# Two normalised channel-product layers on 8 cores: the identity matrix made by VectorE, ten adds by DMA in place of thirteen, weights ahead of x, and a new order of the work

**Trace summary.** The page is one execution under the profiler, slowest core; times in us unless marked ns, Lnnn a source line. Parts: engine busy times, 40 slices in busy tenths (PEclk is TensorE's granted clock), DMA queues, the critical chain, the costliest instruction groups (busy, mean ns, idle before and its releaser), DMA issues.

```text
span 136.0 us, 2162 instructions; the slowest of 8 cores (133.1 to 136.0 us)
## 1 busy us (share of the span) xinstructions
PE 106.4 (78%) x584; PEld 64.9 (48%) x584; DVE 96.1 (71%) x243; ACT 74.6 (55%) x198; POOL 70.4 (52%) x149
## 2 busy tenths in 40 slices
PE   5930069943999799999999999999999999975000
PEld 4710066721446254666556565675474567642000
DVE  1064001146877499989999999999999999899600
ACT  3040004503848999989999898937357863520000
POOL 5000000051900769669449793998796995893000
PEclk9998556998559999999999999999999999999955
DMA  3999999999400026464762539836799998999993
GB/s 92 225 281 277 338 328 328 317 351 329 182 5 2 2 58 115 173 116 116 209 152 108 107 71 203 322 65 122 235 184 203 323 339 160 276 211 255 403 386 147
DMA packets 6987, 27.60 MB, mean 203 GB/s; under 512 B 832, under 2 KB 832, under 8 KB 6976
## 3 DMA queue, kind: packets, MB, share of 16 engines
q1 hardware_dynamic: 5040, 19.79, 41.5%
q0 software_dynamic: 1936, 7.68, 29.8%
HBM read 10.36 MB, written 9.44 MB: 146 GB/s over the span
## 4 chain that ended last, share of the span: by engine, by line
PE 47%; issue 24%; DVE 14%; POOL 7%; ACT 1%; DVEq 0%; POOLq 0%
PE z_ps L462 32%; PE rows_ps L446 9%; POOL s_wide L384 7%; DVE z_ps L569 5%; PE z_ps L469 4%; DVE y_sb L569 3%; DVE x_sb L577 2%; PE stat_ps L435 1%; ACT s_rows L352 1%; DVE beta L550 1%; DVE inv_var L522 0%; ACT s_rows L324 0%; DVE stat_ps L542 0%; DVE s_bias L525 0%; DVE warm L592 0%
## 5 line engine op out<-in xcount | busy, mean ns | idle before, releaser
L462 PE MATMUL z_ps<-x_sb,wt 128*128 128x288 f32 x256 | 74.3, 430 | 3.8 <-DVE x_sb L577 3.6
L384 POOL PARTITION_BROADCAST s_wide<-s_rows x128 | 60.1, 596 | 31.5 <-ACT s_rows L352 18.2
L462 PEld LDWEIGHTS z_ps<-x_sb,wt 128*128 128x128 f32 x256 | 46.3, 194 | 29.4 <-DVE x_sb L577 10.4
L569 DVE SCALAR_TENSOR_TENSOR z_ps<-z_ps,beta,s_wide 128x576 f32<-128x576 f32 x38 | 31.1, 819 | 6.4 <-POOL s_wide L384 5.0
L332 ACT ACTIVATE act_junk<-x_sb 128x1152 bf16<-128x1152 f32 x30 | 34.6, 1155 | 1.3 <-DVE x_sb L577 1.3
L577 DVE TENSOR_TENSOR x_sb<-z_ps,x_sb 128x576 f32<-128x576 f32 x38 | 28.7, 756 | 0.6
L446 PE MATMUL rows_ps<-x_sb,summing 128*32 128x288 f32 x256 | 23.7, 443 | 2.8 <-ACT wt L316 2.1
L352 ACT ACTIVATE s_rows<-s_rows,s_bias,inv_var 128x288 f32<-128x288 f32 x32 | 18.5, 619 | 8.5 <-DVE s_bias L525 8.5
L324 ACT ACTIVATE s_rows<-rows_ps 128x288 f32<-128x288 f32 x32 | 12.9, 403 | 15.2 <-PE rows_ps L446 15.0
L569 DVE SCALAR_TENSOR_TENSOR y_sb<-z_ps,beta,s_wide 128x576 f32<-128x576 f32 x26 | 20.5, 810 | 0.6 <-issue 0.3
L390 POOL DMA_DIRECT2D x_sb<-y_sb x13 | 11.8, 933 | 5.7 <-DVE y_sb L569 5.6
(11 more groups left out here) (35 smaller groups left out, 47.4 us busy)
## 6 DMA issues: line engine op xcount, KB each, us to landing
x_sb<-x SPq DMA_DIRECT2D x16, 576.0 KB, 17.4
out<-x_sb SPq DMA_DIRECT2D x15, 576.0 KB, 4.8
x_sb<-y_sb POOLq DMA_DIRECT2D x13, 576.0 KB, 5.8
w_in<-w SPq DMA_DIRECT2D x2, 448.0 KB, 9.6
out<-x_sb SPq DMA_DIRECT2D x2, 288.0 KB, 5.2
b_in<-b POOLq DMA_DIRECT2D x2, 3.5 KB, 7.8
```

Source lines behind the costliest of these rows:

```text
L384: nc.gpsimd.partition_broadcast(s_wide[:, p % S_RING, ROW * j:ROW * (j + 1)], s_rows[row, p % ROW_RING], channels=C).then_inc(s_spread, 1)
L462: mm = nc.tensor.matmul(z_of(p, a)[:, k], wt[:, layer], unit_of(x_sb[:, g], a)[:, k], start=True, stop=True)
L569: nc.vector.scalar_tensor_tensor(out=to, in0=z, scalar=beta[:, column:column + 1], in1=unit_of(s_wide[:, p % S_RING], a), op0=ALU.add, op1 ...
```

**Old kernel.**

- median of 3 runs: 137.21 us (137.18 to 137.91)
- the profiled execution: 138.11 us
- span of its slowest core (core 4): 136.0 us
- spans of its 8 cores: 133.1 to 136.0 us
- PE, PEld busy: 106.4, 64.9 us
- VectorE, ScalarE, GpSimd busy: 96.1, 74.6, 70.4 us
- HBM read, written: 10.36, 9.44 MB

**Computes.**

```
def gn(v):            # per image and group of 6 columns, over 192 rows and 128 channels
    return (v - mean(v)) / sqrt(var(v) + 1e-5)

def layer(x, W, b):   # W: 7*128 rows of 128, b: 7*128
    kern = einsum('bchw,fc->bfhw', x, W) + b        # then reshaped to (B, 128, 7, H, W)
    return einsum('bchw,bokhw->bohw', x, kern)      # x and kern share no index but place

x = x + layer(gn(x), W0, b0)
x = x + layer(gn(x), W1, b1)
```

**Patch.**

1. The identity matrix is made by VectorE with a scan, a 32x32 transpose and four comparisons; GpSimd's memset and affine_select go, and with them its wait for the identity.
2. Ten adds of layer 1 go by DMA, not thirteen: those of groups 6, 10 and 12 go to VectorE.
3. The weights of layer 0 are loaded ahead of x of group 0, not behind it (`X_AHEAD_OF_W`).
4. The order of the jobs, the sizes of the chains, the order of the stores and all places are new; VectorE squares one group, not two.

```diff
-ORDER = "00010011000101001110100010111111"
-CHAIN_SIZES = (1, 2, 2, 3, 3, 3, 3, 4, 3, 3, 2, 2, 1)
-ADD_BY_DMA = (0, 1, 2, 3, 4, 5, 6, 7, 8, 9, 10, 11, 12)
-SQUARE0_ON_DVE = (0, 1)
+ORDER = "00010110000001111010100010111111"
+CHAIN_SIZES = (1, 2, 2, 3, 3, 3, 1, 6, 3, 3, 3, 2)
+ADD_BY_DMA = (0, 1, 2, 3, 4, 5, 7, 8, 9, 11)
+SQUARE0_ON_DVE = (0,)
...
-W_ACT_PLACES = {("weights", 0): 0.05, ("weights", 1): 2.05}
+W_ACT_PLACES = {("weights", 0): -0.95, ("weights", 1): 1.05}
...
-W_PE_PLACES = {("warm up", 0): -0.95, ("turn", 0): -0.8, ("rows", 0): -0.7, ("turn", 1): 1.1}
+W_PE_PLACES = {("warm up", 0): -0.95, ("turn", 0): -0.9, ("rows", 0): 0.1, ("turn", 1): 2.15}
...
-ADD_PLACES = {0: 8.05, 1: 15.05, 2: 21.05, 3: 27.05, 4: 31.05, 5: 46.05, 6: 38.05, 7: 46.1, 8: 43.05, 9: 52.05,
-    10: 56.05, 11: 56.1, 12: 58.05}
-STORE_ORDER = (0, 1, 2, 3, 4, 6, 8, 5, 7, 9, 10, 11, 13, 12, 14)
+ADD_PLACES = {0: 9.05, 1: 21.05, 2: 16.05, 3: 29.05, 4: 29.1, 5: 37.05, 7: 39.05, 8: 43.05, 9: 52.05, 11: 59.05}
+STORE_ORDER = (0, 2, 1, 4, 3, 6, 5, 7, 8, 9, 10, 12, 13, 11, 14)
 WARM_UP = (14,)
-X_AHEAD_OF_W = 1
+X_AHEAD_OF_W = 0
...
+IDENT_STEPS = 3 + C // QUADRANT
...
         def _(pool):
             def spread(p, a):
 
-                if (p, a) == (0, 0):
-                    pool.wait_ge(ident_ready, 2)
...
-            nc.gpsimd.memset(ident[:], 0.0).then_inc(ident_ready, 1)
-            pool.wait_ge(ident_ready, 1)
-            nc.gpsimd.affine_select(out=ident[:], in_=ident[:], compare_op=ALU.not_equal, fill=1.0, base=0,
-                                    pattern=[[-1, C]], channel_multiplier=1).then_inc(ident_ready, 1)
...
                 if l == 0:
-                    pe.wait_ge(ident_ready, 2)
+                    pe.wait_ge(ident_ready, IDENT_STEPS)
...
+            def make_identity():
+
+                nc.vector.memset(ident[:], 0.0).then_inc(ident_ready, 1)
+                dve.wait_ge(consts_ready, 4)
+                nc.vector.tensor_tensor_scan(along[:], warm[:, 0:QUADRANT].bitcast(F32),
+                                             warm[:, 0:QUADRANT].bitcast(F32), 0.0, ALU.mult, ALU.add).then_inc(ident_ready, 1)
+                dve.wait_ge(ident_ready, 2)
+                nc.vector.transpose(across[:], along[:]).then_inc(ident_ready, 1)
+                dve.wait_ge(ident_ready, 3)
+                for j in range(C // QUADRANT):
+                    at = slice(QUADRANT * j, QUADRANT * (j + 1))
+                    nc.vector.tensor_scalar(ident[at, at], along[at], across[at, 0:1], None,
+                                            ALU.is_equal).then_inc(ident_ready, 1)
...
             nc.vector.memset(summing[:], 1.0 / QUADRANT).then_inc(consts_ready, 1)
+            make_identity()
             other_work(-1)
```

More of the change, by code:

```diff
@@ L45 @@
-MEAN_SQUARE_PLACES = (-0.9, 0.25, 2.5, 4.3, 7.3, 10.25, 13.15, 16.2, 20.1, 23.25, 26.2, 28.1, 30.05)
-ROOT_PLACES = (-0.85, 2.1, 4.05, 4.4, 7.45, 10.4, 13.3, 16.35, 20.15, 23.35, 26.3, 28.15, 30.1)
-W_ACT_PLACES = {("weights", 0): 0.05, ("weights", 1): 2.05}
-S_PLACES = (-0.9, -0.75, 0.05, 3.05, 4.05, 5.05, 6.1, 8.05, 8.1, 9.1, 10.05, 12.05, 13.1, 15.05, 18.05, 19.1,
-    21.05, 23.05, 24.1, 26.05, 28.05, 30.05, 32.05, 33.05, 40.05, 42.05, 43.05, 47.05, 48.05, 49.05, 51.05, 57.05)
-STAT_PLACES = (-0.85, 1.05, 6.05, 9.05, 13.05, 19.05, 24.05, 30.1, 36.05, 44.05, 49.1, 55.05, 58.05)
@@ L52 @@
-W_PE_PLACES = {("warm up", 0): -0.95, ("turn", 0): -0.8, ("rows", 0): -0.7, ("turn", 1): 1.1}
-STEP_PLACES = ((-0.9, -0.85, -0.8, -0.75, -0.55, -0.45, -0.4, -0.35, -0.3),
[12 rows of a table removed]
-OTHER_DVE_PLACES = {("square", 0): -0.95, ("biases", 0): -0.7, ("square", 1): -0.65, ("rows", 0): -0.6, ("biases",
-    1): -0.5}
-ADD_PLACES = {0: 8.05, 1: 15.05, 2: 21.05, 3: 27.05, 4: 31.05, 5: 46.05, 6: 38.05, 7: 46.1, 8: 43.05, 9: 52.05,
-    10: 56.05, 11: 56.1, 12: 58.05}
-STORE_ORDER = (0, 1, 2, 3, 4, 6, 8, 5, 7, 9, 10, 11, 13, 12, 14)
+ORDER = "00010110000001111010100010111111"
@@ new lines @@
+CHAIN_SIZES = (1, 2, 2, 3, 3, 3, 1, 6, 3, 3, 3, 2)
+ADD_BY_DMA = (0, 1, 2, 3, 4, 5, 7, 8, 9, 11)
+SQUARE0_ON_DVE = (0,)
+ROWS_PLACES = (-0.9, 0.1, 0.2, 2.1, 2.2, 2.4, 4.05, 4.15, 4.3, 4.45, 6.05, 7.1, 10.05, 10.2, 10.4, 10.6, 13.05,
+    13.2, 13.3, 13.45, 14.1, 14.25, 17.05, 17.15, 20.15, 23.05, 23.15, 23.3, 26.05, 26.15, 29.05, 29.15)
+SQUARE_PLACES = (None, -0.8, 0.15, 2.15, 0.3, 2.25, 4.1, 2.05, 4.2, 2.35, 4.35, 10.25, 6.1, 7.15, 10.15, 10.3,
+    10.5, 10.1, 13.1, 10.45, 13.4, 14.05, 17.1, 13.25, 14.15, 20.05, 20.2, 23.1, 23.25, 26.1, 26.2, 29.1)
@@ new lines @@
+MEAN_SQUARE_PLACES = (-0.85, 0.25, 2.3, 4.25, 6.15, 10.35, 13.15, 14.2, 18.05, 23.2, 26.25, 29.2)
+ROOT_PLACES = (0.05, 0.35, 2.45, 4.4, 7.05, 10.55, 13.35, 14.3, 20.1, 23.35, 26.3, 29.25)
+W_ACT_PLACES = {("weights", 0): -0.95, ("weights", 1): 1.05}
+S_PLACES = (-0.85, 0.15, 2.05, 3.05, 4.05, 5.1, 7.05, 8.05, 9.1, 10.05, 11.05, 12.1, 15.05, 17.05, 19.05, 21.05,
+    23.05, 24.1, 25.05, 26.05, 28.05, 29.05, 31.05, 32.05, 36.05, 40.05, 43.05, 44.1, 47.05, 48.05, 52.05, 53.05)
+STAT_PLACES = (0.05, 2.1, 5.05, 9.05, 12.05, 19.1, 24.05, 29.1, 33.05, 44.05, 49.05, 54.05)
@@ L75 @@
+W_PE_PLACES = {("warm up", 0): -0.95, ("turn", 0): -0.9, ("rows", 0): 0.1, ("turn", 1): 2.15}
+STEP_PLACES = ((-0.85, -0.75, -0.7, -0.65, -0.6, -0.55, -0.45, -0.4, -0.35),
[11 rows of a table added]
+OTHER_DVE_PLACES = {("square", 0): -0.95, ("biases", 0): -0.9, ("rows", 0): -0.8, ("biases", 1): -0.5}
+ADD_PLACES = {0: 9.05, 1: 21.05, 2: 16.05, 3: 29.05, 4: 29.1, 5: 37.05, 7: 39.05, 8: 43.05, 9: 52.05, 11: 59.05}
+STORE_ORDER = (0, 2, 1, 4, 3, 6, 5, 7, 8, 9, 10, 12, 13, 11, 14)
 WARM_UP = (14,)
-X_AHEAD_OF_W = 1
+X_AHEAD_OF_W = 0
@@ L206, in build @@
         ident = sb("ident", [C, C])
+        along = sb("along", [C, QUADRANT])
+        across = sb("across", [C, QUADRANT])
         z_ps = ctx.enter_context(nc.psum_tensor("z_ps", [C, Z_RING, Z_BANKS, 512], F32))
```

**Predicted.** The prediction took the kernel to be bound by GpSimd before 29 us and mostly by VectorE behind it. Earlier broadcast, added adds and new placing summed as -6.4 + 4.5 - 2.5 = -4.4 us: 132.8 us from 137.2, range 128.5 to 136.5.

**Effect.** New time over old: 0.860, so faster.

The kernel after takes 118.34 us, the median of 4 runs (118.22 to 118.64); the kernel before took 137.56 us beside it (137.18 to 138.37). The ratio is 0.860, with a 95% interval from 0.855 to 0.865: 19.2 us less, where the forecast was 4.4 us less. The profiled execution has spans from 115.1 to 116.3 us.

What follows compares the result with a forecast made beforehand.

Steps and rivals of the forecast that it cites:

- What bounds the start: Start: GpSimd holds VectorE's first multiply at 29.04 us; its gaps of 14.87 and 9.96 us are code fetched in turn.
- One gap goes and one stays: GpSimd's start: without the affine_select only one gap goes; first broadcast near 21.5 us, 6.4 us earlier.
- The fetch starts when the rows are scaled: GpSimd's start: the broadcast's fetch begins with the scaled rows, about 11.5 us, and lasts 9.7 us.
- Three adds more on VectorE cost 4.5 us: VectorE: three adds come back as six of 0.76 us, costing nearly their full 4.5 us unless they fill idle time.
- The new placing gets 2.5 us back: Two 10 us stretches behind the start: new placing and early-turned weights win about 2.5 of 6.6 us idle time.
- The forecast's way to a slower time: GpSimd's start: long gap begins at scaled rows; broadcast 26.5 us, total 140.3 us; chance of slower by over 0.5%: 0.09.

**Why the forecast had the direction right and the size wrong.**

The kernel went from 137.6 to 118.3 us; the forecast was 132.8 us, with 128.5 to 136.5 us as its range. The main cause is the affine_select on GpSimd, which is gone. With the identity made by VectorE as the only change, the kernel took 121.0 us: 16.9 of the 19 us. With an affine_select that nobody reads put back into the kernel after, it took 133.9 us and its first multiply went from 14.5 back to 29.1 us.

- **What bounds the start: right.** The forecast read that GpSimd held the start, since the rows lay scaled at 10.4 us and the first broadcast came at 27.90 us, and it read both of GpSimd's gaps, 14.87 us and 9.96 us, as the fetching of code, not as a wait for data. The spare affine_select brought gaps of 15.40 and 9.46 us back although it held no other engine, which bears out that they belong to the instruction. That code is what is fetched in them is not seen in any record; it is the reading that fits, also with the list of instructions told of below.
- **One gap goes and one stays: wrong, and this is the step that failed.** The forecast gave the first gap to the affine_select and the second to the broadcast, and took only the first away: first broadcast near 21.5 us, 6.4 us won. But a broadcast of constants placed at the start, with no affine_select ahead, ran at 2.74 us, with 0.17 us of idle time in front. The second gap was the way back from the affine_select, so that both hung on it. The first broadcast came at 13.39 us, 0.1 us behind the scaling of its rows, and the start was worth 14.5 us. Both gaps had to go for that: in the kernel before, `beta`, which needs the weights that TensorE turned behind the late identity, was there only at 24.3 us, so without the second gap alone the first multiply could not have come before that. With 14.5 us in place of 6.4 us, the forecast's own sum would have given 124.7 us; the rest is mostly the shorter end, told of below.
- **The fetch starts when the rows are scaled: wrong, with the same step.** There was no fetch left that anything waited for. With x loaded ahead of the weights again the first broadcast came at 13.67 us, so the order of the loads did not delay them. In its arithmetic, 9.7 us from 11.5 us on make 21.2 us, not 21.5 us, and the second gap read 9.96 us.
- **Three adds more on VectorE cost 4.5 us: somewhat too much for VectorE, and wrong for the kernel.** With the identity on VectorE and the old placing, going from thirteen adds by DMA to ten made VectorE's stretch from first multiply to last add 3.3 us longer. The same step shortened the drain behind the last add from 7.8 to 2.5 us, and the time fell from 121.0 to 119.1 us: a gain of 1.9 us where the forecast had a loss of 4.5 us. Put back in the kernel after, the three adds by DMA cost 4.8 us (123.1 us). The forecast had no term for the end, though the trace before showed it: the last add ended at 128.18 us, the span at 136.0 us, and the DMA engines were 99% busy from 111.5 to 128 us (next to last figure of this stretch):

```profile
111.50:128.00 16.50, 11.91 (x53) 7.69 (x52) 15.78 (x38) 4.45 (x13) 9.80 (x20) 1.00 0.99 249
```

- **The new placing gets 2.5 us back: about 0.8 us if anything, and not clear of noise.** The new order, sizes of chains and places, with the weights ahead of x, took the kernel from 119.1 to 118.3 us, and the intervals of the two ratios overlap. Weights ahead of x counted for 0.28 us at the first broadcast. The forecast also counted seven layer-0 groups ahead of the run of layer 1; in the new order six stand there in a row.
- **The forecast's way to a slower time: it did not come about.** It had the long gap paid by GpSimd's first custom instruction, here the broadcast, wherever it stands. The broadcast at 2.74 us excludes it for these executions.

The sum, in times: 16.9 us from the identity, 1.9 us from the ten adds, 0.75 us from placing and load order, the last not clear of noise. Together that is 19.6 us, counted from 137.9 us, which the kernel before took beside the first of these runs.

The clock of TensorE moved too. Its granted mean was 0.911 before and 0.988 after on the slowest core; the kernel before was at 0.75 to 0.76 from 18 to 38 us, behind a start in which TensorE stood idle for 9.3 us ahead of the turning. It did not make the main gain: in the start VectorE waited for GpSimd's broadcast, not for TensorE. Whether it gave a part of the rest isn't shown. With the identity by VectorE as the only change, VectorE's stretch took 97.3 us in place of 99.1 us for the same work, at a granted clock of 1.00 in place of 0.97 there.

The Trainium skill, in "GPSIMD Engine Reference", section "2.1 Instruction dispatch", says that GpSimd's kernels can be loaded at run time and that the first call of a freshly loaded one pays about 6 us with no visible instruction. The trace agrees that nothing is recorded in the gap; its length here is 14.9 to 15.4 us ahead of the affine_select and 9.5 to 10.0 us ahead of the broadcast, and the measurement decides.

What stays open: whether the broadcast's code was there at 2.7 us because it is brought in ahead of the span, or because the execution before had left it.

**What to carry to other kernels.**

On GpSimd, look for idle time put down to "issue" ahead of a lone instruction of another kind, and ahead of the next custom one behind it. One affine_select in front of the broadcasts cost both gaps here, and both went with it; other pairs of instructions were not tried. A small constant such as an identity was cheaper on VectorE, where it took 1.6 us in idle time. Price the end as a term of its own: measure from the last add to the end of the span, and ask which stores are issued behind a wait for a DMA. Work moved from a busy engine to DMA can cost more at the end than it saves in the middle.

**What the runs showed of the hardware that was not expected.**

- GpSimd: 14.9 and 15.4 us ahead of an affine_select and then 9.96 and 9.46 us ahead of the first broadcast behind it, in two kernels; 0.17 us ahead of a broadcast with no affine_select in front. The instruction itself took 0.28 us.
- With thirteen adds by DMA of 576 KB in place of ten, and four in place of two of them started behind 90 us, the last stores of 288 KB took 5.6 us to land in place of 2.2 us, and their issue came 2.6 us behind the last add. The drain was 9.7 us in place of 2.5 us.
